# First cross-attention of a twelve-layer decoder: latents stored twice, two-byte maxima, key floors reduced together with key sums, other load order

**Profiler page.** One profiled execution on the slowest core, in us unless ns is written; L12 is line 12 of the kernel. 1 busy time (PEld: TensorE's weight loads), 2 busy tenths in 40 slices (PEclk: granted clock), 3 DMA queues, 4 the chain that ended last, 5 costly groups with the idle time before them and its releaser, 6 DMA issues.

```text
span 444.0 us, 7721 instructions; the slowest of 8 cores (439.7 to 444.0 us)
## 1 busy us (share of the span) xinstructions
PE 391.5 (88%) x2910; PEld 276.3 (62%) x2930; DVE 292.2 (66%) x733; ACT 192.9 (43%) x397; POOL 222.5 (50%) x248
## 2 busy tenths in 40 slices
PE   2898999999889897999999998989998836898887
PEld 1577999898745543578886464678874313674444
DVE  2988998889868865565634524756346499936463
ACT  3544454442438744275561443465643341114531
POOL 6955978778590030044446999954332169302000
PEclk9999999999999996999999999999999977999999
DMA  6747866000000000989300000000004000460000
GB/s 154 221 119 226 247 190 224 3 3 1 0 1 0 0 2 0 326 289 321 142 1 3 0 1 1 0 1 1 1 0 156 0 0 1 139 241 0 1 2 3
DMA packets 5798, 33.59 MB, mean 76 GB/s; under 512 B 1233, under 2 KB 2050, under 8 KB 4994
## 3 DMA queue, kind: packets, MB, share of 16 engines
q1 hardware_dynamic: 4992, 32.97, 23.2%
q10 hardware_dynamic: 770, 0.13, 0.2%
HBM read 32.96 MB, written 0.03 MB: 74 GB/s over the span
## 4 chain that ended last, share of the span: by engine, by line
PE 52%; DVE 28%; ACT 8%; DMA 4%; issue 4%; POOL 1%; SPq 1%; ACTq 0%; DVEq 0%; POOLq 0%
PE banks L245 6%; DMA room<-in_ctx_rows 4%; DVE room L2613 3%; PE banks L800 3%; PE banks L865 3%; DVE room L2608 3%; PE banks L1611 3%; PE banks L1627 2%; PE banks L1631 2%; PE banks L1628 2%; PE banks L839 2%; PE banks L1612 2%; PE banks L1613 2%; PE banks L1590 2%; PE banks L1902 2%
## 5 line engine op out<-in xcount | busy, mean ns | idle before, releaser
L245 PE MATMUL banks<-ctx_hi 128*128 128x512 bf16 x390 | 101.7, 392 | 13.0 <-DVE room L2613 11.0
L1429 POOL TENSOR_TENSOR room<-room 128x768 bf16<-128x768 f32 (+1 forms) x24 | 40.6, 1693 | 65.9 <-ACT room L1468 39.9
L245 PEld LDWEIGHTS banks<-ctx_hi 128*128 128x128 bf16 x410 | 39.8, 104 | 51.2 <-issue 15.6
L1491 DVE TENSOR_REDUCE room<-banks 128x1 f32<-128x512 f32 x64 | 34.8, 584 | 20.7 <-PE banks L1590 20.1
L1467 ACT ACTIVATE room<-banks 128x768 bf16<-128x768 f32 (+1 forms) x32 | 27.7, 865 | 29.4 <-PE banks L1613 25.8
L506 POOL TENSOR_TENSOR room<-room 128x1792 f32<-128x1792 f32 x7 | 23.5, 3358 | 14.5 <-ACT room L696 14.5
L1611 PE MATMUL banks<-room,ctxT_hi 97*128 97x256 bf16 x104 | 28.5, 274 | 0.0
L1612 PE MATMUL banks<-room,ctxT_hi 96*128 96x256 bf16 x104 | 28.4, 273 | 0.0
L1613 PE MATMUL banks<-room,ctxT_lo 96*128 96x256 bf16 x104 | 28.1, 270 | 0.0
L1468 ACT ACTIVATE room<-banks 128x768 f32<-128x768 f32 (+1 forms) x32 | 27.5, 860 | 0.0
L589 DVE TENSOR_REDUCE room<-room 128x128 f32<-128x1792 f32 x8 | 26.6, 3328 | 0.3
(11 more groups left out here) (583 smaller groups left out, 904.7 us busy)
## 6 DMA issues: line engine op xcount, KB each, us to landing
room<-in_moe SPq DMA_DIRECT2D x1, 6144.0 KB, 31.5
room<-in_ctx_rows SPq DMA_DIRECT2D x9, 637.0 KB, 6.8
room<-in_ctx_T SPq DMA_DIRECT2D x8, 624.0 KB, 6.5
room<-in_moe SPq DMA_DIRECT2D x1, 4100.0 KB, 15.8
room<-in_l1s SPq DMA_DIRECT2D x1, 2048.0 KB, 9.8
room<-in_l1x SPq DMA_DIRECT2D x1, 1920.0 KB, 12.2
room<-in_l2x SPq DMA_DIRECT2D x1, 1920.0 KB, 35.5
room<-in_moe_b SPq DMA_DIRECT2D x1, 1024.0 KB, 6.8
```

The costliest lines, as they stand in the source:

```text
L245: g.nc.tensor.matmul(g.ps[:, bank, :], rows[:, 0:P], rows[:, 0:BANK], start=True, stop=True)
L1429: eng.tensor_tensor(pl[k % 3][:, 0:n, :], pf[k % 2][:, 0:n, :], ph[k % 3][:, 0:n, :], ALU.subtract).then_inc(sem, 1)
L1491: v.tensor_reduce(pm[:, u // 4, u % 4:u % 4 + 1], unit_bank(b, u)[:, 0:n], AX.X, ALU.max).then_inc(f["x_red"].sem, 1)
```

**Starting point.**

| what | before |
| --- | --- |
| time, median of 3 runs | 447.0 us (445.55 to 490.66) |
| profiled execution: its time, span of the slowest core | 446.02 us, 444.0 us |
| layer 0, from the start to its last addition to x | 0 to 125.7 us |
| busy in 50 to 80 us (30 us) | PE 29.41, DVE 27.97, POOL 24.11, ACT 14.63 us |
| busy in 80 to 110 us (30 us) | PE 29.58, DVE 26.26, POOL 22.72, ACT 12.20 us |
| starts of the maximum over keys (L589, DVE), batches 1 to 7 | 44.93, 56.50, 66.61, 79.28, 88.01, 100.69, 108.47 us |
| the floor of the key sums (L551, DVE), one | 0.19 us at times, up to 1.13 us |
| one transpose of the maximum (L851, PE) | 0.33 us |
| second rows of the context landed, first statistics of them | 15.73 us, 15.85 us |
| one state-space product on POOL (L2364, L2365, L2366) | 1.28 + 1.28 + 1.27 us |
| the sum after the products (L2372 to L2376, POOL) | 370.64 to 381.9 us |

**Reference program.**

```python
# layer 0: context xc, latents l; q and k are RMS-normalised per head (2 heads of 64)
kv  = layernorm(xc) @ Wkv.T                      # 1601 context keys
lkv = layernorm(l) @ Wlkv.T                      # 64 latent keys, joined to them
k   = k / max(|k|, floor) * kn_g                 # the floor is 1e-8 after scaling
attn = softmax(mask(q @ k.T)); out = (attn @ v) @ Wo.T + bo
...
# layer 9: top-k attention, and a diagonal state-space convolution
topv, topi = top_k(scores, 32); probs = softmax(topv); attn_mean = scatter(probs).mean(heads)
dC = C * (exp(dt*A) - 1) / A
K  = 2 * Re(sum_n dC[d,n] * exp(dt*A[d,n] * l))  # the kernel of 64 taps, from the weights alone
y  = causal_conv(x, K) + x * D_skip
```

**Patch.**

- Layer 0: the latents fill their chunk twice (ScalarE copies the transposed latents), in place of zeros and the masking matmul. The maximum over keys is written in bf16, and its transpose and broadcast use a bf16 identity. The floor lies beside the key sums, and a second reduction takes the larger, in place of an elementwise maximum. The statistics, the deviations and the fillers of the first batches stand in another order; TensorE's two steps for the maximum stand inside the key groups of batch b+2. The loads of rows 1, 6 and 7 and of the weights are reordered. The last batch's subtraction and exponential are made in two halves. The second half of a copy of the context (`own_low`) comes after the first key fold. There are six filler matmuls in place of five.
- State space: VectorE's denominators move from layer 0 to layer 4; of GpSimd's products, five in layer 5 and three in layer 9 become one in layer 5, two in layer 6 and five in layer 9.
- Layer 9: the selection matrices of the first tile are scaled on ScalarE, and 1/H moves to a later copy.

```diff
...
         ln(p.memset(g.cT_hi[96:97, :], 1.0))
-        ln(p.tensor_copy(g.ident_bf, g.ident))
...
-    floor = [late.take(NCH + 1)[0:KP] for _ in range(3)]
+    sf = [late.take(4 * (NCH + 1)).rearrange("p (c h two) -> p c h two", h=2, two=2)[0:KP] for _ in range(3)]
...
-    mxp, mq = late.take(P)[0:KP], late.take(1)
+    mxp, mq = late.take(2 * P, BF16)[0:KP, 0:P], late.take(4, BF16)[:, 0:1]
...
-    padrow = late.take(KP)[0:1]
...
+    LAST = (slice(0, 7), slice(7, NCH + 1))
...
         load_rows(e, 0)
+        e.wait_ge(setup["x_in"].sem, setup["x_in"](16))
         load_T(e, 0)
+        e.wait_ge(rows_in[0].sem, 16)
+        load_rows(e, 1)
         e.dma_start(g.w["l0x"][:, first:], g.a["l0x"][:, first:]).then_inc(f["l0_w_late"].sem, 16)
-        load_rows(e, 1)
         load_rows(e, 2)
+        e.wait_ge(f["l0_mask"].sem, f["l0_mask"](1))
+        load_mask(e, 0)
...
                 load_T(e, b + 3)
+            if b >= 2 and b + RB - 2 < B:
+                e.wait_ge(f["o_mm"].sem, f["o_mm"](b - 1))
+                load_rows(e, b + RB - 2)
...
                 e.dma_start(g.w[name], g.a[name]).then_inc(g.w_in[name].sem, 16)
-            if b >= 2 and b + RB - 2 < B:
-                e.wait_ge(f["o_mm"].sem, f["o_mm"](b - 1))
-                load_rows(e, b + RB - 2)
...
         ln, p = g.link["pool"], nc.gpsimd
-        p.memset(latT, 0.0).then_inc(f["l0_lat_zero"].sem, 1)
-        e.wait_ge(f["l0_lat_zero"].sem, f["l0_lat_zero"](1))
-        ln = g.link["pool"]
...
         ln(p.memset(wall[DC:DC + 2, :, :], 1.0))
-        ln(p.memset(padrow, MASKED))
         for i in range(3):
-            ln(p.memset(floor[i][:, LAT:LAT + 1], 64.0e-16))
+            ln(p.memset(sf[i][:, LAT, :, 1], 64.0e-16))
         ln(p.memset(lnfloor, LN_FLOOR))
-        p.memset(padrow[:, 0:S], 0.0).then_inc(f["l0_zero"].sem, 1)
+        p.tensor_copy(g.ident_bf, g.ident).then_inc(f["l0_zero"].sem, 1)
...
             ln(p.tensor_copy(g.cT_hi[0:DC, :], ctxT[0][0:DC, :]))
+
+        def own_low():
             p.tensor_tensor(g.cT_lo, ctxT[0][0:DC, :], g.cT_hi[0:DC, :], ALU.subtract).then_inc(f["l0_own"].sem, 1)
...
         key_fold(0)
+        own_low()
...
-        e.wait_ge(f["s_last"].sem, f["s_last"](1))
+        e.wait_ge(f["s_last"].sem, f["s_last"](2))
...
         e.wait_ge(setup["consts"].sem, setup["consts"](1))
-        e.wait_ge(f["l0_lat_zero"].sem, f["l0_lat_zero"](1))
...
                 e.wait_ge(f["k_inv"].sem, f["k_inv"](b))
-            ln(v.tensor_reduce(ksum, ksq[b % 2].rearrange("p c (h d) -> p c h d", h=2)[:, :, :, 0:32], AX.X, ALU.add))
-            v.tensor_tensor(ksum, ksum, floor[b % 3][:, :, None].to_broadcast([KP, NCH + 1, 2]), ALU.max).then_inc(f["k_sum"].sem, 1)
+            ln(v.tensor_reduce(sf[b % 3][:, :, :, 0], ksq[b % 2].rearrange("p c (h d) -> p c h d", h=2)[:, :, :, 0:32], AX.X, ALU.add))
+            v.tensor_reduce(ksum, sf[b % 3], AX.X, ALU.max).then_inc(f["k_sum"].sem, 1)
...
         e.wait_ge(f["l0_zero"].sem, f["l0_zero"](1))
-        variances(1)
+        row_stats(e, 1)
...
         v.tensor_scalar(qinv, g.ps[:, 3, :], 64.0e-16, None, ALU.max).then_inc(f["q_max"].sem, 1)
-        row_stats(e, 2)
+        row_variances(e, 1)
...
         v.scalar_tensor_tensor(out=qn, in0=g.ps[:, 2, :], scalar=qfac, in1=qinv, op0=ALU.mult, op1=ALU.mult).then_inc(f["q_ready"].sem, 1)
-        row_variances(e, 2)
+        variances(2)
...
         i.then_inc(f["l0_F_dve"].sem, 1)
+        key_sums(0)
         row_stats(e, 3)
-        key_sums(0)
-        row_variances(e, 3)
...
             key_max(b)
+            if b == 0:
+                row_variances(e, 3)
...
                 g.ffn_prep["dve_scales"](e)
-                g.s4["dve_den"](e)
...
         t = s[(B - 1) % 3]
-        v.tensor_tensor(t, t, mrow[:, None, :].to_broadcast([KP, NCH + 1, P]), ALU.subtract).then_inc(f["s_last"].sem, 1)
+        for part in LAST:
+            n = part.stop - part.start
+            v.tensor_tensor(t[:, part, :], t[:, part, :], mrow[:, None, :].to_broadcast([KP, n, P]), ALU.subtract).then_inc(f["s_last"].sem, 1)
...
             ln(a.activation(lnv, mv.rearrange("p (c two) -> p c two", two=2)[:, :, 1], ACT.Ln, bias=g.eps5[0:KP, :]))
-            a.activation(floor[b % 3][:, 0:NCH], lnv, ACT.Exp, bias=lnfloor[0:KP, :])
+            a.activation(sf[b % 3][:, 0:NCH, :, 1], lnv[:, :, None].to_broadcast([KP, NCH, 2]), ACT.Exp, bias=lnfloor[0:KP, :])
...
         def probs(b):
-            done = (f["s_shift"].sem, f["s_shift"](b + 1)) if b < B - 1 else (f["s_last"].sem, f["s_last"](1))
-            e.wait_ge(*done)
-            a.activation(s[b % 3], s[b % 3], ACT.Exp).then_inc(f["s_p"].sem, 1)
+            if b < B - 1:
+                e.wait_ge(f["s_shift"].sem, f["s_shift"](b + 1))
+                a.activation(s[b % 3], s[b % 3], ACT.Exp).then_inc(f["s_p"].sem, 1)
+                return
+            for i, part in enumerate(LAST):
+                e.wait_ge(f["s_last"].sem, f["s_last"](i + 1))
+                a.activation(s[b % 3][:, part, :], s[b % 3][:, part, :], ACT.Exp).then_inc(f["s_p"].sem, 1)
...
         deviations_T(0)
-        e.wait_ge(f["l0_mask"].sem, f["l0_mask"](1))
-        load_mask(e, 0)
...
         a.activation(latr[0:S, :, :], g.ps[0:S, 4:6, :].rearrange("p a (b d) -> p (a b) d", d=D), ACT.Copy).then_inc(f["l0_latr"].sem, 1)
-        deviations(1)
+        a.activation(latT[:, :, S:], latT[:, :, 0:S], ACT.Copy).then_inc(f["l0_lat2"].sem, 1)
...
         a.activation(qinv, qsq, ACT.Exp, scale=-0.5).then_inc(f["q_inv"].sem, 1)
+        e.wait_ge(f["l0_mask"].sem, f["l0_mask"](1))
+        deviations(1)
...
         e.wait_ge(first_norm["rows"].sem, first_norm["rows"](1))
-        fill_early(2)
+        fill_early(1)
...
-        def keys(b, between=None):
+        def keys(b, between):
...
                 k = NKS * b + i
-                if i == 2 and between is not None:
-                    between(1)
+                if i in between:
+                    between[i]()
...
                     e.wait_ge(f["k_sq"].sem, f["k_sq"](k - 1))
+                if b == 0 and LAT in chunks:
+                    e.wait_ge(f["l0_lat2"].sem, f["l0_lat2"](1))
...
         e.wait_ge(f["l0_w_late"].sem, 16)
-        keys(0, fill_early)
+        keys(0, {2: lambda: fill_early(1)})
...
         i.then_inc(f["l0_F_lat"].sem, 1)
+        fill_early(1)
...
                 else:
-                    t.matmul(o, latT[:, b, :], wlat[:, b, :], start=True, stop=False)
-                    m = t.matmul(o, padrow, g.ones[0:1, :], start=False, stop=True)
+                    m = t.matmul(o, latT[:, b, :], wlat[:, b, :], start=True, stop=True)
...
                 e.wait_ge(f["s_mrow"].sem, f["s_mrow"](b))
-            t.transpose(misc[:, 0:KP], mxp, g.ident[0:KP, 0:KP]).then_inc(f["s_maxT"].sem, 1)
+            t.matmul(misc[:, 0:KP], mxp, g.ident_bf[0:KP, 0:KP], start=True, stop=True).then_inc(f["s_maxT"].sem, 1)
...
             e.wait_ge(f["s_mq"].sem, f["s_mq"](b + 1))
-            t.matmul(misc[0:KP, P:2 * P], mq.to_broadcast([P, KP]), g.ident, start=True, stop=True).then_inc(f["s_mb"].sem, 1)
+            t.matmul(misc[0:KP, P:2 * P], mq.to_broadcast([P, KP]), g.ident_bf, start=True, stop=True).then_inc(f["s_mb"].sem, 1)
...
             for c in range(NCH):
+                if b == B - 1 and c == LAST[1].start:
+                    e.wait_ge(f["s_p"].sem, f["s_p"](B + 1))
...
         deviations_T(2)
-        keys(1, fill_early)
+        keys(1, {2: lambda: fill_early(1)})
...
                 values(1)
-            max_T(b)
             if b + 2 < B:
-                keys(b + 2)
-            if b == B - 2:
-                values(0)
-            max_bcast(b)
+                keys(b + 2, {1: lambda: max_T(b), 3: lambda: max_bcast(b)})
+            else:
+                max_T(b)
+                if b == B - 2:
+                    values(0)
+                max_bcast(b)
...
                 weighted(b - 1)
+            else:
+                fill_early(1)
...
         start_layer(g, e, layer)
+        if layer == 6:
+            e.wait_ge(ln1["ready"].sem, ln1["ready"](1))
+            g.s4["pool_products"](e, range(1, 3))
...
         ln1["dve"](e)
+        g.s4["dve_den"](e)
...
         start_layer(g, e, 5)
-        g.s4["pool_products"](e, range(0, 5))
+        g.s4["pool_products"](e, range(0, 1))
...
         e.wait_ge(f["k_all"].sem, f["k_all"](1))
-        e.wait_ge(f["k_sel"].sem, f["k_sel"](1))
+        e.wait_ge(f["k_sel_act"].sem, f["k_sel_act"](1))
...
         fill(g, 26, 2)
-        e.wait_ge(f["k_sel"].sem, f["k_sel"](2))
+        e.wait_ge(f["k_sel_dve"].sem, f["k_sel_dve"](1))
...
             if k == 0:
+                e.wait_ge(f["k_inv"].sem, f["k_inv"](1))
+                ln(s.activation(sel[0], g.fold, ACT.Copy, scale=zi[0]))
+                s.activation(unsel[0], sel[0], ACT.Copy, scale=-1.0).then_inc(f["k_sel_act"].sem, 1)
...
-        def finish(k):
+        def inverse_sum(k):
```

(27 more changed lines are left out.)

**Estimate beforehand.** In layer 0's body TensorE was taken as the limit, VectorE close behind. Layer 0's 8 plus layer 6's 2.4 less layer 9's 2 gave 8.4 us less, taken as 8: 439.0 us, range 433.5 to 444.5.

**Effect.** The edit hardly moved the run time (+0.46%).

The changed kernel takes 448.4 us (median; 446.8 to 451.9) where the kernel before takes 447.2 us in the same runs. The ratio is 1.0046, with a 95% interval of 1.0028 to 1.0063: a little slower, where 8 us less were forecast. The profiled execution took 448.26 us; its spans by core go from 439.8 to 446.5 us.

The account below looks back on a forecast made before the run.

Parts of the forecast that it names:

- about 2 us are lost: Layer 9: two more 3.8 us products delay the kernel copy and ScalarE's second exponential past 5.2 us slack; about 2 us lost.
- the sentence on the other side: Layer 0 gains swallowed by VectorE and waits, layer 9 loses 4 us, a TensorE stretch at lower clock: 450 us.
- Layer 0, forecast 8 us less: Layer 0 as a whole, from its start, body, last batch and one more filler: 8 us less.
- the body: Layer 0's batches: masking matmul gone, cheaper broadcast and transpose, up to 1.0 us a batch; VectorE limits early batches; 5 us counted.
- the maximum's two steps in bf16: Layer 0, TensorE: broadcast (0.4 us a batch in float32) and transpose (0.33) estimated at 0.1 us each in bf16.
- The last batch in halves: Layer 0's last batch: half the 2.04 us subtraction and half the 1.70 us exponential leave the chain, 1.8 us less.
- The start of layer 0: Start of layer 0: rows 1 land sooner and queries no longer wait for their variances, 1.5 us less.
- Layer 6, forecast 2.4 us less: Layer 6: two fewer GpSimd products before VectorE's low half return 1.6 us; the normalisation is freed of about 0.8.
- The moved search scaling: Layer 9: the scaling moved to ScalarE does not shorten the loss of about 2 us there.

**Why the prediction was wrong.**

**The main cause.** In layer 9 the change loses 7.4 to 9.7 us, more than the 6 us that it gains in layer 0 and the 2 us behind it (medians of the cores). Of that loss 2.7 to 2.8 us are waiting and 4.7 to 6.9 us are half clock. With two more products on GpSimd ahead of it, the sum of the state-space kernel comes at 383.5 us on the slowest core. ScalarE works its list in order: it waits 14.8 us for that sum to copy it, and the exponential of the second tile, ready long before, stands behind the copy. VectorE's masked selection waits for the exponential until 385.5 us. TensorE has no fillers left (matmuls whose results nobody uses, there to keep it busy) and idles for 3.85 us, and at its next matmul the granted clock is at half, where it stays for 13.7 us; the first 20 matmuls take 4.53 us where they took 2.45. With that copy moved behind the exponentials, and nothing else, the kernel took 438.3 us in place of 448.4. With only 16 more fillers there, which leave the wait and take away the idleness, it took 441.2 us.

**The step that failed** is the prediction's "about 2 us are lost" in layer 9. It saw how the wait would come about: two products of 3.8 us, the copy at nearly 390 us, the exponential behind it, 5.2 us of slack. As a wait that term was nearly right (2.7 to 2.8 us, on all eight cores). It stopped there. The fillers ahead of the selection lasted exactly to it before the change (they ended at 391.0, the matmuls began at 391.04), so every microsecond by which the selection comes later is idle time of TensorE, and what follows are matmuls on the critical path, a stretch of 10.4 us at full clock and of 15.1 to 17.3 us at half. The term was sized as 2 us and measured 7.4 to 9.7 us. The clock stood only in the sentence on the other side, as something that might happen, and not as the consequence of this wait.

**Layer 0, forecast 8 us less.** Near in size on the cores whose clock stayed full: six of eight came to the last addition of layer 0 at 116.5 to 118.9 us, where the eight did at 122.8 to 126.3 us, which is 6.7 us less by the medians; core 4 alone went from 125.4 to 117.5 us, 7.9 less. Of these 7.9, 1.3 are from the start, 5.7 from the body (57.8 in place of 63.5 us from the second to the last maximum), 0.5 from there to the last subtraction and 0.4 from the last batch. For the body 5 us were forecast; by the medians of the cores it is 4.2. It comes from the masking matmul gone, the maximum's two steps in bf16 (0.22 to 0.23 us each, where 0.1 was estimated), and the floor of the key sums at 0.21 us each time where it took up to 1.13; no run separates these. The floor was an elementwise maximum of two operands in SBUF and is now a reduction of one. In the kernel before, four of its six instances in the body began while GpSimd was scaling rows; they took 0.66 to 1.13 us, and each ended 0.04 to 0.05 us after GpSimd did. The other two took 0.19 us. All six reductions took 0.21 us, five of them begun beside that same scaling. The Trainium skill, SBUF — State Buffer, section Who interferes with whom, says that a VectorE instruction with two SBUF inputs contends with a GpSimd instruction that reads SBUF, and that a `tensor_reduce` never does on trn2. The trace agrees.

The last batch in halves was forecast at 1.8 us and gave 0.4: from the start of the subtraction to the last addition of layer 0, 11.6 us became 11.2. TensorE is still at the weighted sum of the batch before, which has to be copied out of its bank first. Subtraction and exponential end sooner, but this second wait was close behind the first: TensorE had waited 1.10 us there, and no more than that was to be had.

**The start of layer 0, a second miss.** Forecast as 1.5 us won, it won 1.3 us at the second maximum of core 4. But two of the eight cores fell to half clock around 20 us and came to the last addition of layer 0 at 119.8 and 122.0 us, and the time is that of the slowest core. On both of them the 6.5 KB row of deviations took 4.3 us to land, with the reordered loads issued 4 to 5 us before it and still in flight, and TensorE waited 1.7 us for it. The row took 3.1 to 4.5 us over the eight cores, where it had taken 2.1 to 3.0. In the six profiles with the new load order, 19 of 48 cores lost clock between 10 and 30 us; in the two with the old order, none of 16. With the first loads alone in their old order the row took 2.1 to 3.2 us, no core came to that addition after 118.9 us, and the kernel took 446.7 us; a second filler in place of one at the start left two cores cold. So the load order is what the lost clock goes with, but not all of it by way of that row: 5 of the 19 fell already at 13.7 to 15.4 us, ahead of the row, after TensorE had waited 1.9 to 2.9 us for ScalarE, and cores on which the row was as late kept full clock. What decides between the cores stays open. Where core 4 won 7.9 us, the slowest core of the profile ended layer 0 only 3.3 us sooner than the slowest core before.

**Layer 6, forecast 2.4 us less.** Nearly right: VectorE's low half (the subtraction that makes the second half of a split operand) fell from 2.55 to 0.94 us, and the whole stretch from layer 0 to layer 9 from a median of 229.4 to 227.6 us. What the prediction did not see is that the moved denominators make GpSimd start the powers of the state-space kernel 4.0 us after the last addition of layer 3 where it was 0.4 us. With only the products put back, they ran up to the first low half of layer 6, the clock was at half for 6.8 us on seven cores (3.4 on one), and that stretch took 233.1 to 235.3 us; with the denominators put back as well, 228.4 to 229.8. This has a part in why the later products are needed at all.

**The moved search scaling** (ScalarE scales the selection matrices of the first tile) was forecast to shorten nothing, for the late sum hid it. That holds for the change as made. Without the late sum it is worth 1.1 us: 32.2 us from the first search to the selection, where it was 33.3. So the late sum costs 3.8 us of waiting, and the scaling takes 1.1 of them back.

**Summed up**, for core 4 of both profiles: 7.9 less in layer 0, 2.8 less up to layer 9, 2.8 and 6.9 more in it, 0.5 more behind it: 0.5 less in all. For the slowest cores of the profiles (core 4 before, core 5 after): 3.3 and 3.0 less, 2.75 and 6.15 more: about 2.5 more, as measured. With layer 0's part of the change alone, and all else as before, the kernel took 442.8 us, ratio 0.9912.

**What to carry to other kernels.**

When a wait on TensorE's path grows, look at what keeps TensorE busy up to it: fillers are cut to a length, and here 3.85 us of idleness behind their end cost 4.7 to 6.9 us more in what followed. When work moves to an idle engine, follow its result to whoever waits for it, and ask what stands behind that wait in the same engine's list, though it needs nothing of it; here one line moved was worth 10 us. Splitting a last step in halves pays only if the engine that takes it over is free by then.

**What the runs showed of the hardware.**

- Here the clock fell after short waits, and TensorE had not been idle throughout. In layer 9 it fell from full to half (2.4 to 1.2 GHz) after a wait of 3.85 us with fillers at full clock up to it. At the start of layer 0 it fell on a core whose longest wait between 10 and 19 us was 1.7 us, and which was busy for 3.06 of the 5 us up to 20 us. That share alone does not tell which cores fall: a core with 4.18 of 5 us kept full clock, but so did one with 2.88, and what decides between them is left open. The Trainium skill, TensorE: Matmul & The Clock Gate, section What's actually happening, says that a hardware monitor sets the share of clock pulses by how busy TensorE has been recently. In layer 9 the trace agrees: the clock fell behind the 3.85 us of idleness and, with more fillers in their place, did not.
- The fall at the start is not the same on all cores of one program: two to five of eight cores, by the profile, in the six profiles with the new load order. The cores that it hit came to the last addition of layer 0 at 118.2 to 122.4 us, the others of those profiles at 116.2 to 119.0 us.
- The transfer of 6.5 KB, issued while loads of 320 and 637 KB were in flight, took 3.1 to 4.5 us to land, where the same transfer took 2.1 to 3.0 us before the change.
- A VectorE maximum of two operands in SBUF took 0.19 us by itself and 0.66 to 1.13 us where it began beside a GpSimd multiplication of SBUF operands, and then ended 0.04 to 0.05 us after it.
